# LayerNorm of tiles 8 to 15 taken apart and moved, and the first head's weights cast by the DMA queue instead of by GpSimd

**Profiler page.** The page is one execution under the profiler, slowest core; times in us unless marked ns, Lnnn a source line. Parts: engine busy times, 40 slices in busy tenths (PEclk is TensorE's granted clock), DMA queues, the critical chain, the costliest instruction groups (busy, mean ns, idle before and its releaser), DMA issues.

```text
span 2073.4 us, 28769 instructions; the slowest of 8 cores (2064.7 to 2073.4 us)
## 1 busy us (share of the span) xinstructions
PE 2050.1 (99%) x9738; PEld 942.6 (45%) x9738; DVE 704.8 (34%) x1177; ACT 496.0 (24%) x886; POOL 371.7 (18%) x996
## 2 busy tenths in 40 slices
PE   8899999999999999999999999999999999999999
PEld 5344444444444444444444444444444444444444
DVE  6644444442231231231245444544311211211211
ACT  4444434431011011011024443444210110110110
POOL 2344444444000000000103333333300000000000
PEclk9999999999999999999999999999999999999999
DMA  8657898879545445445714243434862452452432
GB/s 248 145 85 109 122 118 141 133 143 233 158 145 155 138 146 167 129 142 154 147 42 73 50 80 68 85 70 82 187 199 71 132 163 71 142 152 71 153 82 82
DMA packets 217422, 259.91 MB, mean 125 GB/s; under 512 B 136000, under 2 KB 153792, under 8 KB 217280
## 3 DMA queue, kind: packets, MB, share of 16 engines
q1 hardware_dynamic: 189056, 206.68, 34.7%
q0 software_dynamic: 28224, 51.39, 18.9%
HBM read 244.39 MB, written 46.14 MB: 140 GB/s over the span
## 4 chain that ended last, share of the span: by engine, by line
PE 97%; DMA 2%; DVE 1%; issue 0%; ACT 0%; SPq 0%; POOL 0%; DVEq 0%; ACTq 0%; POOLq 0%
PE R L385 63%; PE U L723 16%; PE OA L750 11%; PE U L500 2%; PE OA L532 2%; PE OA L527 1%; DMA ktok<-kT 1%; DMA wst<-wv 1%; PE R L479 1%; SPq L199 0%; PE R L356 0%; DVE ropeA L416 0%; DVE st L299 0%; DVE ropeB L417 0%; DVE st L300 0%
## 5 line engine op out<-in xcount | busy, mean ns | idle before, releaser
L385 PE MATMUL R<-xnT,wgu 128*128 128x512 bf16 x3072 | 667.0, 379 | 0.0
L385 PEld LDWEIGHTS R<-xnT,wgu 128*128 128x128 bf16 x3072 | 300.3, 98 | 361.0
L723 PE MATMUL U<-wd_sb,hT 128*128 128x512 bf16 x1536 | 336.7, 379 | 0.0
L695 DVE TENSOR_TENSOR hT<-sg,R 128x512 bf16<-128x512 bf16 x192 | 131.7, 687 | 491.2 <-PE R L385 490.1
L686 ACT ACTIVATE sg<-R 128x512 bf16<-128x512 f32 x192 | 114.8, 598 | 568.4 <-PE R L385 562.2
L723 PEld LDWEIGHTS U<-wd_sb,hT 128*128 128x128 bf16 x1536 | 150.3, 98 | 181.2
L750 PE MATMUL OA<-wo_sb,ogl 128*128 128x512 bf16 (+1 forms) x1024 | 224.5, 377 | 0.0
L512 DVE SCALAR_TENSOR_TENSOR S<-S,U 128x1024 bf16<-128x1024 bf16 x112 | 136.7, 1221 | 197.8 <-PE U L500 197.8
L757 DVE TENSOR_TENSOR g<-g,OA 128x1024 f32<-128x1024 f32 (+2 forms) x33 | 39.0, 1181 | 427.2 <-PE OA L750 427.1
L750 PEld LDWEIGHTS OA<-wo_sb,ogl 128*128 128x128 bf16 x1024 | 100.2, 98 | 119.3
L734 ACT ACTIVATE g<-U 128x1024 f32<-128x1024 f32 x32 | 32.8, 1025 | 481.4 <-PE U L723 481.4
(11 more groups left out here) (95 smaller groups left out, 1679.4 us busy)
## 6 DMA issues: line engine op xcount, KB each, us to landing
wgu<-wgu_bf SPq DMA_DIRECT2D x192, 512.0 KB, 4.0
og_sp<-og SPq DMA_DIRECT2D x128, 128.0 KB, 4.6
ox<-x SPq DMA_DIRECT2D x32, 512.0 KB, 4.5
out<-ox SPq DMA_DIRECT2D x31, 512.0 KB, 3.1
wd_sb<-fdw POOLq DMA_DIRECT2D x48, 256.0 KB, 7.1
xa<-x SPq DMA_DIRECT2D x16, 512.0 KB, 9.9
xl<-x SPq DMA_DIRECT2D x16, 512.0 KB, 3.9
wgu_bf<-fgw POOLq DMA_DIRECT2D x24, 256.0 KB, 7.0
```

Source lines behind the costliest of these rows:

```text
L385: ins = e.matmul(ring[r][:, :], l, m, start=(k == 0), stop=(k == KC - 1))
L695: t_ev = DVE.do(lambda e: e.tensor_mul(out=hT[:, m * 512:(m + 1) * 512], in0=sg[:, g0:g0 + 512], in1=ring[r][:, :]), sDVE)
L723: ins = e.matmul(U[:, n * 512:(n + 1) * 512], hT[:, k * 512 + tt * 128:k * 512 + (tt + 1) * 128], wd_sb[:, k * D + n * 512:k * D + (n + 1) ...
```

**Timings so far.**

| | before |
|---|---|
| time, median of 3 runs | 2075.64 us (2075.29 to 2140.39) |
| time of the profiled execution | 2074.98 us |
| its span, slowest core (of 2064.7 to 2073.4) | 2073.4 us |
| TensorE busy | 2050.1 us (99%) |
| VectorE busy | 704.8 us (34%) |
| ScalarE busy | 496.0 us (24%) |
| GpSimd busy | 371.7 us (18%) |
| TensorE in the chain that ended last | 97% |
| mean granted clock, by core | 0.995 to 0.997 |

**Computes.**

```python
xn = _layernorm(x)                                  # x: 16 x 2048 x 1024, f32
# retention, 4 heads, key width 256, value width 512
q, k = apply_rotary(xn @ Wq, xn @ Wk)               # per head
v = xn @ Wv
o = chunk_retention(q * 256 ** -0.5, k, v, gamma)   # state S carried along the sequence
s = (rmsnorm(o, gn_weight) * silu(xn @ Wg)) @ Wo
# feed-forward, hidden width 3072, int32 weights times 1/127
h = silu(xn @ wg.T) * (xn @ wu.T)
x = x + s * silu(h @ wd.T)
```

**Patch.** It does two things, both in the first sequence only. The weights of the first head are no longer loaded as f32 by SyncE's queue into six staging buffers and cast by GpSimd: each piece is one DMA of GpSimd's queue, which casts on its way to its bf16 place, with a semaphore of its own. These twelve DMAs wait for x tile 1 only; the loads of x tiles 4 and on wait for weight pieces. The LayerNorm of tiles 8 to 15 stood in four places (after groups 14, 19, 26 and 31), each with the statistics of two tiles, the chain for the reciprocal root, two normalisations on ScalarE and two transposes. Now tiles 8 to 11 have statistics and chain after groups 11 and 13 and the normalisation after groups 13 and 15; tiles 12 to 15 have the statistics of one tile after each of the groups 24, 25, 30 and 31, the chains after 26 and 32, and the normalisation of one tile after each of 28, 29, 33 and 34. The loads of x tiles 10 and 11 come earlier.

```diff
@@ -151,7 +151,6 @@
         WB.append((at("wq" + nm, 2048, BF16, o), at("wk" + nm, 2048, BF16, o + 4096),
                    at("wv" + nm, 4096, BF16, o + 8192), at("wg" + nm, 4096, BF16, o + 16384)))
     xn0 = at("xn0", 8 * D, BF16, r2 + 24576)
-    wst = at("wst", 6 * 1024, F32, r2)
     r3 = take(24576)
     hT = at("hT", HM * 512, BF16, r3)
     BL = []
@@ -187,7 +186,7 @@
     U = nc.alloc_psum_tensor("U", [128, 1024], F32)
 
     S = {n: Sem(nc, n) for n in (
-        "pe act dve poolc const gn wo0 w0 w1 w2 w3 w4 w5 "
+        "pe act dve poolc const gn wo0 w0 w1 w2 w3 w4 w5 w6 w7 w8 w9 w10 w11 "
         "xl0 xl1 xa0 xa1 xa2 xa3 xa4 xa5 xa6 xa7 ox0 ox1 ox2 st0 st1 st2 "
         "ogs0 ogs1 ogs2 ogs3 kt0 kt1 xt0 xt1 xt2 xt3 ogl0 ogl1 cs0 cs1 cs2 cs3 "
         "wgu0 wgu1 wgu2 wgu3 wgu4 wgu5 wdb wdc pc0 pc1 pc2 pc3 "
@@ -595,23 +594,16 @@
         w_tok[(s, h, which)] = [(0, dma(POOL, S[p + "ABC"[wi]], WB[wi][which][:, j * 1024:(j + 1) * 1024],
                                         src[h, :, j * 1024:(j + 1) * 1024]))]
 
-    wst_free = [None] * 6
-    n_wst = [0]
+    landed = {}
 
     def w_first(which, *js):
 
         for j in js:
-            q = n_wst[0] % 6
-            n_wst[0] += 1
             src = w_src[which][0]
-            st = wst[:, q * 1024:(q + 1) * 1024]
-            SP.wait(wst_free[q])
-            t_ld = dma(SP, S[f"w{q}"], st, src[0, :, j * 1024:(j + 1) * 1024])
-            POOL.wait(t_ld)
-            wst_free[q] = POOL.do(lambda e, st=st, j=j: e.tensor_copy(
-                out=WB[0][which][:, j * 1024:(j + 1) * 1024], in_=st), sPC)
-            w_tok.setdefault((0, 0, which), []).append((j * (2 if which > 1 else 4), wst_free[q]))
-            w_use[1] = wst_free[q]
+            q = (0, 2, 4, 8)[which] + j
+            landed[which, j] = dma(POOL, S[f"w{q}"], WB[0][which][:, j * 1024:(j + 1) * 1024],
+                                   src[0, :, j * 1024:(j + 1) * 1024])
+            w_tok.setdefault((0, 0, which), []).append((j * (2 if which > 1 else 4), landed[which, j]))
 
     def w_pieces(s, h):
         return [(s, h, w, j) for w in range(4) for j in range(4 if w > 1 else 2)]
@@ -797,6 +789,10 @@
     def apply0(t, act):
         ln_tok[t] = ln0_apply(t, ln_tok["c"], act)
 
+    def norm_late(t):
+        apply0(t, True)
+        ln0_trans(t, ln_tok[t])
+
     def x_load(*ts):
         for t in ts:
             xa_load(t)
@@ -805,11 +801,13 @@
     x_load(0, 1)
     consts()
     x_load(2, 3)
+    POOL.wait(xa_tok[1])
     w_first(2, 0, 1, 2, 3)
+    SP.wait(landed[2, 1])
     x_load(4, 5)
-    w_first(0, 0, 1)
     cs_load(0)
     x_load(6, 7)
+    w_first(0, 0, 1)
     w_first(1, 0, 1)
     w_first(3, 0, 1, 2, 3)
 
@@ -824,7 +822,8 @@
     ln0_pair(2)
     apply0(2, False)
     apply0(3, True)
-    x_load(8, 9)
+    SP.wait(landed[1, 1])
+    x_load(8, 9, 10, 11)
     cs_load(1)
 
     def ln0_step(p):
@@ -844,20 +843,23 @@
             apply0(7, True)
         elif p in (8, 9):
             ln_trans_pe(p - 2, ln_tok[p - 2])
-            if p == 9:
-                x_load(10, 11)
         elif p == 11:
             x_load(12, 13)
             cs_load(2)
             x_load(14, 15)
             cs_load(3)
             gn_load()
-        elif p in (14, 19, 26, 31):
-            t = {14: 8, 19: 10, 26: 12, 31: 14}[p]
-            ln0_pair(t)
-            for u in (t, t + 1):
-                apply0(u, True)
-                ln0_trans(u, ln_tok[u])
+        if p in (13, 15):
+            norm_late(p - 5)
+            norm_late(p - 4)
+        if p in (11, 13):
+            ln0_pair(p - 3)
+        elif p in (24, 25, 30, 31):
+            ln0_stats({24: 12, 25: 13, 30: 14, 31: 15}[p])
+        elif p in (26, 32):
+            ln_tok["c"] = ln0_chain(2 if p == 32 else 0, 2)
+        elif p in (28, 29, 33, 34):
+            norm_late({28: 12, 29: 13, 33: 14, 34: 15}[p])
 
 
     late = {15: (-2,), 16: (0,), 17: (1,), 18: (2, 3), 19: (4, 5), 20: (6, 7), 21: (8,), 22: (9, 10), 23: (11,)}
```

**Estimate beforehand.** TensorE was taken to bound the kernel, busy for 99% of the span; 12 us from two waits and their clock plus 3 at the start, less 1, gave 2075.6 - 14 = 2061.6 us, predicted as 2061.5, between 2054 and 2070.

**Outcome.** New time over old: 0.9972, so close to no change.

| | before | after |
|---|---|---|
| time, median of 10 runs | 2076.9 us | 2071.28 us |
| ratio to before, 95% interval | | 0.9972 [0.9961, 0.9982] |
| time of the profiled execution | 2074.98 us | 2066.99 us |
| its span, slowest core | 2073.4 us | 2065.4 us |
| its span, median of the 8 cores | 2067.5 us | 2063.5 us |

The change gains 0.28%, some 5.8 us of 2076.9 us, with an interval clear of one and far inside 2%. Runs disturbed by a lower clock on a whole die are in the medians but not in the ratio, so the ratio is the measure throughout. The forecast was a gain of 14 us.

A forecast was written before the change was run, and what follows sets the result against it.

The forecast's parts named there:

- TensorE's two waits of 5.1 and 4.4 us: First 140 us: waits for a state update and a gate evacuation; with lost clock 14.7 us, of which 12 counted as gain.
- The start gains 3 us, since GpSimd's casts fall away: At the start: 2 of the 4.7 us wait for wv casts, plus 1 of 3.4 us lost to low clock from 20 us.
- the bytes are the same: DMA engines, 99% busy from 20 to 40 us: unchanged bytes offered against starvation by the casting DMAs, though not excluding it.
- The strongest way to the other side: At the start: twelve queued casting DMAs starve x tiles and first wq pieces; TensorE stands 20 us, time 2081 us; no chance given.
- 1 us off for new waits on transposes and loads: First 140 us: transposes and loads that move together cause new waits, taking 1 us from the 15 us gain.

**Why the prediction was wrong.**

The forecast was 2061.5 us in a range of 2054 to 2070; the time is 2071.28 us. Main cause of what was measured: the moved LayerNorm takes 12 us out of the stretch from the first state update to the fourth 512-token block, and the twelve casting DMAs, with the new order of the first loads, put 6 us into the start, where TensorE now waits for late x tiles. With the LayerNorm part alone, and the staged loads and GpSimd's casts as before, the kernel took 2063.5 us (ratio 0.9939); with both it took 2071.28 us (0.9972).

- **TensorE's two waits of 5.1 and 4.4 us, with the clock they cost, are worth about 12 us of the 14.7 that they add up to: right.** In the profiled executions the stretch from the first state update to the fourth block went from 58.1 to 45.7 us, and to 46.1 us with the LayerNorm part alone. The clock did count: it was 0.83 from 60 us and 0.91 from 100 us before, and is 1.00 in both after. Both waits came from the place of the LayerNorm in VectorE's and ScalarE's order, and splitting two tiles' statistics, chain and normalisation over several groups left a wait of 1.5 us for the masked scores (`atm`) and one of 1.0 us for a transpose.
- **The start gains 3 us, since GpSimd's casts fall away: wrong, and this is the step that failed.** The start lost 6.3 us, an error of 9 us in a sum of 15. The casts did fall away, with little gain: TensorE's wait for wv went from 4.7 to 2.5 us on the slowest cores, but in the median of the cores only from 2.9 to 2.4 us. And the prediction took it that "the bytes are the same". Those read are (244.39 MB over the span, before and after); it looked at how many there were, not at which came first. In one queue of SyncE's the loads had been issued in the order of their use: wv, x tiles 4 and 5, wq, x tiles 6 and 7, wk, wg. Two things undid this. SyncE now waits for the second wv piece before it issues x tiles 4 and 5, at 14.6 to 18.4 us over the cores instead of 6.3 to 7.9 us. And with the weights in a queue of their own the two queues divide the engines: wk and wg (3 MB as read), issued from 12.4 us on, took engine time from x tiles 5 to 7. On the slowest core TensorE stood still for the pair of tiles 4 and 5 from 29.2 us, and had its first use of wk at 42.9 and of wg at 52.4 us. The weights' queue had 72.2% of the engines from 10 to 40 us, the x tiles' 29.7%.
- **The strongest way to the other side, named with 2081 us, was that the twelve casting DMAs starve the x tiles and TensorE stands for 20 us: right in kind, too large in size, and given too little weight.** TensorE's wait for normalised tiles was 4.9 to 7.5 us over the cores, and the loss at the start 6.3 us.
- **1 us off for new waits on transposes and loads: right in size**, 1.0 us for a transpose on the slowest core.

What shows the cause and doesn't only argue it: with wk held until x tile 5 had landed and wg until tile 7 had, everything else as in the change, the first state update started at 53.8 us instead of 58.8, and the ratio fell to 0.9944 [0.9929, 0.9959], just clear of the change's. In the medians of the cores tile 4 came to VectorE only 0.3 us sooner, at 25.3 us, but tile 5 at 27.3 instead of 29.2 us and tile 6 at 32.1 instead of 37.3 us, and TensorE's wait for normalised tiles fell from 6.3 to 2.3 us. With SyncE's wait taken out, so that x tiles 4 and 5 were issued at once, the wait for x was exchanged for 8.0 us of wait for wv, and the first update came at 57.2 us. So that wait is what holds tiles 4 and 5 up, but the loss isn't its fault alone: with all the weights queued, either order of the two tried made something late that was wanted early.

The Trainium skill, "DMA: Bandwidth & Descriptors", section "Queues, rings and completion order", states that each DMA engine takes turns between the queue rows it has work for, a packet at a time. That a second queue takes engine time from the first is what this trace shows: from 10 to 40 us the two together fill the 16 engines, with 72.2% and 29.7%. That the turns are equal it doesn't show, if a packet of the profile is one of the page's: from 18 to 28 us the profile counts 638 packets for the weights' queue and 258 for the x tiles', with x tiles in the other queue throughout.

What stays open: the casting DMAs took somewhat more engine time for what they read. From 10 to 40 us it is 72.2% of 30 us for 6.1 MB read (two bytes read for each byte of the 3.07 MB written), 3.5 us a MB, against 98.7% of 30 us for 9.42 MB before, 3.1 us a MB. In the run with the hold the start is still 1.3 us later than before. How much of this is due to this, how much to SyncE's wait and to wv and wq beside tiles 4 and 5 wasn't tried.

Also open is why the start's 5.7 us with the casting DMAs alone gave a ratio of only 1.0011 [0.9988, 1.0035]. TensorE's wait for `ktok` (the keys, transposed by a DMA) near 280 us, 0 to 4.1 us by core, bears on it, since it often decides which core ends last. With x tiles 4 and 5 issued at once, the four cores that waited 3.5 to 4.0 us for it (clock 0.83 in the 20 us around it) spanned 2066.1 to 2066.8 us, and the four that waited 1.1 us or less 2058.8 to 2061.8 us, all with the same start to within 1.1 us. In the trace of before three cores waited 1.9 to 4.1 us for it, and with the casting DMAs alone one core, for 1.3 us. What makes this wait long or short on a core wasn't tested.

**What to carry to other kernels.**

A single DMA queue is also a schedule: here the loads came in the order in which they were issued, and that was the order of need. Work moved to a second queue loses that order, so hold back what is wanted late until what is wanted early has landed; here two waits on GpSimd, the issuing engine, were worth 5 us of the start. And when a diff does two things, price each with its own marker in the trace: the sum of the two hid a loss of half the gain.

**What the runs showed of the hardware.**

Held back until x tile 5 had landed, and so with the pieces of wv and wq already there, a casting DMA of wk (256 KB written) landed in 5.0 us; with all twelve queued at once it took 17.4 us, and one of wg 23.5 us. For each MB read the casting DMAs took 3.5 us of all 16 engines, the plain f32 loads before 3.1 us. Every stop of TensorE of 4 to 6 us between 14 and 420 us, over all cores of the six traces, was accompanied by a stretch at the lower of its two clock levels, 1.2 instead of 2.4 GHz (granted 0.74 to 0.91 of full over the 20 us around it). The smaller waits behind the start after the change, 2.7 us and less on the slowest core, were accompanied by none: from 60 us on its granted clock stayed at 1.00. Stops between these went either way: 1.00 around one of 3.55 us with the LayerNorm part alone, 0.91 around one of 2.85 us after the change.
